# First 64 maxima as 128-row products, maxima moved within the step, sums divided at once, shift turn behind the values

## The diff under test

The first 64 maxima use `qz`, in which each head's queries stand in their half of the 128 rows and the other half is zero, and take all 128 rows of the keys. For that the rows of `kst` that no load writes are set by memsets on VectorE and GpSimd, in place of four DMAs. Eight fillings stand ahead of the first maximum, not six. In a step the order of maxima, scores and passes is another, and heads 0 and 1 change places among the maxima. VectorE takes the reciprocal of the sums and the division at unit 7, not at 8 and 9. The turn of the shift comes behind the step's values, and what uses it one unit later.

```diff
@@ -30,6 +30,7 @@
 AHEAD = UQ + LD
 HR = 51
 RB = 12
+F0 = 8
 NX = 12
 CLIP = 10000.0
 EPS = 1e-5
@@ -106,6 +107,9 @@
                 return v_raw[:, 544 * c:544 * c + 512].rearrange("p (n t) -> p n t", n=2)
             return ctx4[:, late_slot[c], :, :]
 
+        first_q = ctx.enter_context(ExitStack())
+        qz = first_q.enter_context(nc.sbuf_tensor("qz", [P, 4, T], F32R))
+        first_q.close()
         low = sb("low", [P, 4, T])
         low_pairs = low[:, :, :].rearrange("p (i e) t -> p i e t", e=2)
         accs = sb("accs", [P, T])
@@ -328,11 +332,11 @@
 
         def fill(m):
 
-            return m - m // 6 + 6 if m % 6 < 5 else None
+            return m - m // 6 + F0 if m % 6 < 5 else None
 
         def after_fill(f):
 
-            return f - 6 + (f - 6) // 5 + 2
+            return f - F0 + (f - F0) // 5 + 2
 
         def bank_of_max(n):
 
@@ -364,6 +368,10 @@
                 else:
                     eng.wait_ge(head_out, 2 * (m + 1))
 
+        def head_of_max(m):
+
+            return (1, 0, 2, 3)[m % 4]
+
         def unit_at(n):
 
             return n // 4 * 4 + (0, 2, 1, 3)[n % 4]
@@ -457,16 +465,6 @@
                 sp.dma_start(early[0:C2, first:end, CH:2 * CH],
                              a["ctxT"][first:end, P:C, :].rearrange("c p t -> p c t")).then_inc(ctx_in[n], 16)
 
-            def ones_rows():
-
-                sp.wait_ge(ones_set, 2)
-                for r in (32, 96):
-                    one = kst[r:r + 3, 0:1, 0:512].bitcast(F32)
-                    sp.dma_start(kst[r:r + 3, 0, 512:RB * 512].bitcast(F32).rearrange("p (n q) -> p n q", q=512),
-                                 one.to_broadcast([3, RB - 1, 512])).then_inc(ones_set, 16)
-                    sp.dma_start(kst[r:r + 3, 1, :].bitcast(F32).rearrange("p (n q) -> p n q", q=512),
-                                 one.to_broadcast([3, RB, 512])).then_inc(ones_set, 16)
-
             def load_ctx(slot, c):
 
                 sp.dma_start(ctx4[:, slot, 0, :], a["ctxT"][c, 0:P, :]).then_inc(ctx_in[slot], 16)
@@ -512,7 +510,7 @@
                 cols = slice(b * T, (b + 1) * T)
                 sp.wait_ge(qscr_w, 64 if q < 4 else 256)
                 if 1 <= q < 3:
-                    sp.wait_ge(qst_in, 64 * q)
+                    sp.wait_ge(qst_in, 64 * (q + 1))
                 for e in range(2):
                     sp.dma_start(qst[64 * e:64 * e + 32, to:to + 2, :].bitcast(F32),
                                  qscr1[r0:r0 + 64, :, cols].rearrange("(i e d) r t -> e (d r) i t", i=2, e=2)[e]
@@ -528,11 +526,18 @@
             load_early(1, 2, 1)
             load_early(2, 4, 2)
             load_early(4, 8, 3)
-            ones_rows()
             write_k(0)
             write_k(1)
             write_q(0)
             write_k(2)
+            sp.wait_ge(qscr_w, 64)
+            sp.wait_ge(rows_set, 5)
+            for e in range(2):
+                heads_of = qz[:, :, :].rearrange("p (i e) t -> p i e t", e=2)[:, :, e, :]
+                sp.dma_start(heads_of[64 * e:64 * e + 32, :, :].bitcast(F32),
+                             qscr1[0:64, :, 0:T].rearrange("(i e d) r t -> e (d r) i t", i=2, e=2)[e]).then_inc(qst_in, 16)
+                sp.dma_start(heads_of[64 * e + 35:64 * e + HR, :, :].bitcast(F32),
+                             qscr2[0:64, 0:T].rearrange("(i e d) t -> e d i t", i=2, e=2)[e]).then_inc(qst_in, 16)
             load_q(0)
             for c in range(3, 16):
                 write_k(c)
@@ -548,6 +553,7 @@
                 sp.wait_ge(ctx_in[slot], ctx_sem(c)[1] - 32)
                 load_ctx(slot, c)
             sp.wait_ge(stacks_in[3], 128)
+            sp.wait_ge(zero_set, 2)
             for n in range(8, 10):
                 load_block(n)
             load_q(1)
@@ -678,6 +684,11 @@
             pool.wait_ge(consts, 8)
             for c in range(16):
                 k_split(c)
+                if c == 7:
+                    pool.wait_ge(k_2, 8)
+                    for r in (32, 96):
+                        pool.memset(kst[r:r + 32, :, 8 * 512:RB * 512].bitcast(F32), 1.0).then_inc(zero_set, 1)
+                    pool.wait_ge(zero_set, 2)
             for b in range(1, B):
                 q_split(b)
 
@@ -745,7 +756,7 @@
                     to = 2 * ((q + 2) % 3)
                     for r in (32, 96):
                         pool.memset(qst[r:r + 3, to:to + 2, :].bitcast(F32), 0.0).then_inc(zero_set, 1)
-                    pool.wait_ge(zero_set, 2 * q)
+                    pool.wait_ge(zero_set, 2 + 2 * q)
                 with pool.If(clipping != 0):
 
                     for t in range(UQ):
@@ -920,6 +931,7 @@
 
             def load_first(n):
 
+                act.wait_ge(ones_set, 2 if n < 4 else 4)
                 act.wait_ge(*written(2 * n))
                 act.wait_ge(*written(2 * n + 1))
                 if n >= 4:
@@ -966,7 +978,7 @@
             act.activation(pre[:, :], epsc[:, :], ACT.Exp)
             for c in range(16, KLEAD - 1):
                 k_first(c)
-            act.wait_ge(rows_set, 8)
+            act.wait_ge(rows_set, 9)
             shift_rows(0)
             k_first(KLEAD - 1)
             for n in range(2, 6):
@@ -992,7 +1004,7 @@
                     c = v_job(q, t // 8)
                     if c is not None:
                         v_copy_half(c, t % 8 // 4)
-                if t == 59 and q + 1 < NQ:
+                if t == 60 and q + 1 < NQ:
                     shift_rows(q + 1)
 
             def root(k, half):
@@ -1125,15 +1137,19 @@
 
             early = v_raw[:, 0:8704].rearrange("p (c w) -> p c w", w=544)
             dve.memset(early[C2:C2 + 1, 0:3, CH:2 * CH], 1.0).then_inc(rows_set, 1)
-            for r in (32, 96):
-                dve.memset(kst[r:r + 3, 0, 0:512].bitcast(F32), 1.0).then_inc(ones_set, 1)
             dve.memset(wv[C2:C2 + 1, 1, :], 0.0).then_inc(rows_set, 1)
+            dve.memset(qz[:, :, :].bitcast(F32), 0.0).then_inc(rows_set, 1)
             dve.memset(shrow[:, :].bitcast(F32), 0.0).then_inc(rows_set, 1)
             dve.memset(spad[:, :, :, :], 0.0).then_inc(rows_set, 1)
-            dve.wait_ge(rows_set, 4)
+            dve.wait_ge(rows_set, 5)
             for r in (32, 96):
                 dve.memset(shrow[r:r + 3, :].bitcast(F32), 1.0).then_inc(rows_set, 1)
                 dve.memset(qst[r:r + 3, :, :].bitcast(F32), 0.0).then_inc(rows_set, 1)
+
+            def ones_rows(first, end):
+
+                for r in (32, 96):
+                    dve.memset(kst[r:r + 32, :, first * 512:end * 512].bitcast(F32), 1.0).then_inc(ones_set, 1)
 
             def norm_part(first, end):
 
@@ -1169,7 +1185,7 @@
                 if m == 0:
                     wait(dve, m_row, q - 1)
                 dve.wait_ge(max_ps, n + 1)
-                at = mxp[:, q % 2, m % 4, m % 8 // 4, m // 8:m // 8 + 1]
+                at = mxp[:, q % 2, head_of_max(m), m % 8 // 4, m // 8:m // 8 + 1]
                 dve.reduce_max(at, bank_of_max(n)[:, :], AX.X).then_inc(max_red, 1)
 
             def shift_step(q, t):
@@ -1199,12 +1215,12 @@
                     dve.wait_ge(m_clip, 2 * q + 2)
                     dve.tensor_tensor(sparts[:, :, :, 2], sres[:, :, :], sparts[:, :, :, 1],
                                       ALU.subtract).then_inc(m_3, 1)
-                elif t == 59:
+                elif t == 60:
                     dve.wait_ge(shift_ps, q + 1)
                     wait(dve, flag_set, q)
                     dve.tensor_reduce(flagf[0:1, :], shift_bank(q)[0:1, 0:P], AX.X, ALU.max,
                                       apply_absolute_value=True).then_inc(flag_abs, 1)
-                elif t == 60:
+                elif t == 61:
                     dve.wait_ge(flag_abs, q + 1)
                     if q > 0:
                         dve.wait_ge(clip_done, UQ * (q - 1) + 1)
@@ -1257,8 +1273,10 @@
             norm_scale(0, 2, 1)
             dve.wait_ge(wq_in, 32)
             dve.tensor_scalar(bqs[:, :], bq[:, :], DH ** -0.5, None, ALU.mult).then_inc(bqs_set, 1)
+            ones_rows(0, 4)
             dve.wait_ge(q_1, 1)
             dve.tensor_tensor(q_sb[:, :, 0:T], q_sb[:, :, 0:T], q1[:, :, 0:T], ALU.subtract).then_inc(q_2, 1)
+            ones_rows(4, 8)
             dve.wait_ge(x_rest, 16)
             norm_part(2, NT)
             dve.wait_ge(ln_sq, 2)
@@ -1316,9 +1334,8 @@
                 q, t = n // UQ, n % UQ
                 if n + AHEAD < NU:
                     reduce_unit(n + AHEAD)
-                if t == 8 and q > 0:
+                if t == 7 and q > 0:
                     take_sums(q - 1)
-                if t == 9 and q > 0:
                     normalise(q - 1)
                 if q + 1 < NQ:
                     shift_step(q + 1, t)
@@ -1697,13 +1714,17 @@
 
                 q, m = n // UQ, n % UQ
                 if m == 0:
-                    pe.wait_ge(qst_in, 64 * (q + 1))
+                    pe.wait_ge(qst_in, 64 * (q + 2))
                     if q > 2:
```

(35 more changed lines are left out.)

## What the kernel has to compute

```python
def _L0_xattn_ref(query, key_value, Wq, bq, Wk, bk, Wv, bv, Wo, bo):
    H, D, scale = 16, 16, 16 ** (-0.5)
    q = (query @ Wq + bq).reshape(B, Nq, H, D).transpose(0, 2, 1, 3)      # B 4, Nq 256
    k = (key_value @ Wk + bk).reshape(B, Nkv, H, D).transpose(0, 2, 1, 3) # Nkv 4096, 192 wide
    v = (key_value @ Wv + bv).reshape(B, Nkv, H, D).transpose(0, 2, 1, 3)
    attn = jnp.clip(jnp.einsum('bhqd,bhkd->bhqk', q, k) * scale, -10000.0, 10000.0)
    attn = softmax(attn)
    return jnp.einsum('bhqk,bhkd->bqhd', attn, v).reshape(B, Nq, 256) @ Wo + bo

x = x + _L0_xattn_ref(_layernorm(x), ctx_768, ...)
x = x + _L0_attn_ref(_layernorm(x), ...)
x = x + _L0_ffn_ref(_layernorm(x), ...)
```

## Where the time went without the edit

| | |
|---|---|
| time, median of 3 runs | 1235.82 us (1234.45 to 1237.55) |
| the profiled execution: time, span | 1235.44 us, 1233.7 us |
| mean granted TensorE clock | 0.935 |
| busy: TensorE, VectorE, ScalarE, GpSimd | 1099.1, 791.7, 750.1, 373.6 us |

### Profiler output for the unedited kernel

One profiled execution on the slowest core, in us unless ns is written; L12 is line 12 of the kernel. 1 busy time (PEld: TensorE's weight loads), 2 busy tenths in 40 slices (PEclk: granted clock), 3 DMA queues, 4 the chain that ended last, 5 costly groups with the idle time before them and its releaser, 6 DMA issues.

```text
span 1233.7 us, 29233 instructions
## 1 busy us (share of the span) xinstructions
PE 1099.1 (89%) x11517; PEld 709.2 (57%) x11521; DVE 791.7 (64%) x1499; ACT 750.1 (61%) x1429; POOL 373.6 (30%) x438
## 2 busy tenths in 40 slices
PE   7899888899898989989898988989889888987997
PEld 6566465565565556555555655555555554555655
DVE  3334577577777877777787777766776612594553
ACT  2111278587777878777787877765766746324432
POOL 4422355344444444444344433140000000202320
PEclk9658899899999999999999999987997989998999
DMA  8731654344454445445444444222342000000001
GB/s 205 233 111 42 190 170 144 116 141 144 128 159 135 135 141 147 134 142 150 132 145 130 148 143 120 63 66 74 104 125 58 25 27 2 1 1 2 3 1 35
DMA packets 117032, 128.66 MB, mean 104 GB/s; under 512 B 19955, under 2 KB 91126, under 8 KB 116864
## 3 DMA queue, kind: packets, MB, share of 16 engines
q1 hardware_dynamic: 111392, 120.29, 33.0%
q10 hardware_dynamic: 5472, 6.23, 2.1%
HBM read 88.42 MB, written 37.75 MB: 102 GB/s over the span
## 4 chain that ended last, share of the span: by engine, by line
PE 64%; DVE 18%; issue 9%; ACT 5%; DMA 2%; SPq 1%; ACTq 0%; POOLq 0%; POOL 0%; DVEq 0%
PE acc L1762 19%; DVE mxp L1173 12%; PE st L1722 12%; PE mx L1708 9%; PE misc L1708 4%; PE st L1570 3%; PE kps L1674 2%; DVE free_k L1408 2%; PE acc L1570 2%; ACT prob L982 1%; PE setB L2022 1%; PE kps L1570 1%; ACT prob L1070 1%; DMA kscr<-o_sb 1%; PE mx L1565 1%
## 5 line engine op out<-in xcount | busy, mean ns | idle before, releaser
L1173 DVE TENSOR_REDUCE mxp<-mx 128x1 f32<-128x512 f32 x709 | 465.6, 683 | 219.4 <-PE mx L1708 219.4
L982 ACT ACTIVATE prob<-st 128x512 f32<-128x512 f32 x704 | 385.7, 598 | 157.9 <-PE st L1722 157.1
L1722 PE MATMUL st<-qst,kst 51*128 51x256 f32 x2048 | 398.1, 304 | 9.1 <-ACT prob L982 8.8
L1722 PEld LDWEIGHTS st<-qst,kst 51*128 51x128 f32 x2048 | 316.0, 192 | 127.0 <-issue 76.8
L1708 PE MATMUL mx<-kst,qst 51*128 51x512 f32 x709 | 282.0, 457 | 47.5 <-DVE mxp L1173 31.5
L1173 DVE TENSOR_REDUCE mxp<-misc 128x1 f32<-128x512 f32 x315 | 215.1, 683 | 64.2 <-PE misc L1708 64.2
L982 ACT ACTIVATE xn<-st 128x512 f32<-128x512 f32 x320 | 176.5, 598 | 56.4 <-PE st L1722 55.7
L1762 PE MATMUL acc<-prob,v_raw 128*17 128x256 f32 x2816 | 196.2, 398 | 9.4 <-issue 5.4
L1708 PEld LDWEIGHTS mx<-kst,qst 51*128 51x128 f32 x709 | 131.3, 194 | 114.3 <-DVE mxp L1173 85.0
L1708 PE MATMUL misc<-kst,qst 51*128 51x512 f32 x315 | 137.6, 437 | 22.8 <-DVE mxp L1173 14.9
L1674 PE MATMUL kps<-w_hi,ctx_p 64*128 64x256 f32 x564 | 153.5, 315 | 0.0
(11 more groups left out here) (424 smaller groups left out, 1256.5 us busy)
## 6 DMA issues: line engine op xcount, KB each, us to landing
kst<-kscr SPq DMA_DIRECT2D x240, 128.0 KB, 2.5
kscr<-kraw SPq DMA_DIRECT2D x100, 256.0 KB, 2.6
kst<-kscr SPq DMA_DIRECT2D x240, 64.0 KB, 2.6
ctx<-in_ctxT SPq DMA_DIRECT2D x93, 128.0 KB, 2.6
ctx<-in_ctxT SPq DMA_DIRECT2D x184, 64.0 KB, 2.4
kscr<-prob SPq DMA_DIRECT2D x16, 256.0 KB, 3.6
kscr<-o_sb SPq DMA_DIRECT2D x12, 256.0 KB, 4.1
qscr<-v_raw SPq DMA_DIRECT2D x8, 256.0 KB, 2.5
```

The source lines that it names most:

```text
L982: act.activation(exps(unit_at(n)), st_bank("scores", unit_at(n))[:, :], ACT.Exp).then_inc(exp_done, 1)
L1173: dve.reduce_max(at, bank_of_max(n)[:, :], AX.X).then_inc(max_red, 1)
L1722: mm = pe.matmul(st_bank("scores", n)[:, h * T:(h + 1) * T], kst[row, j // 2, at:at + P], qst[row, 2 * (q % 3) + j // 2, :], start=True, s ...
```

## Measured

The kernel now needs 7.7% less time.

| | before | after |
|---|---|---|
| time, median | 1235.1 us (1227.6 to 1237.6) | 1138.8 us (1136.3 to 1141.7) |
| ratio, 95% interval | | 0.923 (0.918 to 0.928) |
| the profiled execution: time, span | 1235.44, 1233.7 us | 1140.12, 1138.4 us |
| mean granted TensorE clock | 0.935 | 0.952 |
| busy: TensorE, VectorE, ScalarE, GpSimd | 1099.1, 791.7, 750.1, 373.6 us | 1053.3, 810.1, 726.6, 380.4 us |

The kernel is 96.3 us faster, 7.7% by the ratio. That is 16 us under the low end of the forecast range.

The account below looks back on a forecast made before the run. TensorE was taken to bound both places: at half clock in the start, waiting for reductions in the steady steps. The sum 1235.8 - 17 - 25 - 13 = 1180.8 us was given as 1182, range 1155 to 1225.

Parts of the forecast that it names:

- The clock of the start: Start, 43 to 103 us: 128-row products may hold the clock, 23 us less; counted as 17 with DMA nearly filling the stretch.
- The order of the step: Steady steps of 3.17 us: scores and passes between the maxima cover the reduction, saving 25 of 45 us of TensorE waits.
- The division: Dividing the sums at once ends most of 20.5 us, fourteen TensorE waits for o_sb: 13 us saved.
- The turn of the shift: Turn placed behind the values: saves 2 us at most, left out of the sum.

## Review

### Why the time fell, and why the prediction was too cautious

The main cause is the new order of the step together with the exchange of two heads. Before, TensorE waited in nearly every step of four units for VectorE to reduce the first maximum, because the fourth needed its PSUM bank. With the order and heads of before put back the kernel took 1194.8 us, 56.0 more, with steps of 3.16 us for 2.88. With the old order left alone and only the reductions cut from 683 to 419 ns, the kernel before fell from 1230.6 to 1155.4 us, with steps of 2.91 us. So the wait was what made the steps long, though part of these 75 us came with a granted clock of 1.00 for 0.96 in the main loop. The changed kernel also exchanges heads 0 and 1; without that it took 1185.0 us, with steps of 3.08 us. The first maximum then ran ahead of the scores in the same half of the rows and not beside them, ScalarE began its exponentials later, and TensorE waited 0.20 us a step for it. The new order without the exchange is thus worth only 1194.8 - 1185.0 = 9.8 us. The Trainium skill, "TensorEngine Tiling (Array Packing)", Key Properties, says that different tiles can load weights and multiply in parallel; the trace agrees, with a maximum and two score halves that begin 0.01 us apart.

The other parts, each taken back alone: the padded products are worth 25.9 us, the early division 25.0, and the later turn of the shift with its later copies costs 23.1. With the order and heads, 56.0 + 25.9 + 25.0 - 23.1 = 83.8 of the 96.3 us. The remaining 12.5 us are in no single run, and each term is sure to some 10 us only, as the runs compared are from different calls. The memsets in place of the DMAs and the two more fillings ahead were not tried alone, and parts that meet need not add up.

Point by point:

- The clock of the start. Forecast: products on 128 rows hold the clock, worth 23 us, but 17 because DMA would nearly fill the stretch. Measured: 25.9 us. With 51 rows again the clock was 0.50 from 40 to 80 us, with TensorE busy for 39.9 of 40 us. With 128 rows it was 0.54 from 40 to 44 us, 0.61 to 48, and 1.00 from there to 100 us. So the products on 128 rows did not hold the clock, which fell with them too, behind 2.45 us without a matmul; they let it come back. The size was low by the limit of DMA, which did not appear: its share was 0.61 from 60 to 80 us and 0.28 in the next 20 us. The 27 us of DMA work would not have filled the 37 us of the stretch either. The Trainium skill, "TensorE: Matmul & The Clock Gate", Part 1, says that the clock is set by how busy the engine has been. By that rule alone the engine that was busy for 39.9 of 40 us should have had the full clock; the trace disagrees, and what it shows is that it matters which products the engine is busy with. Whether it is their number of rows or the alternation of 51 and 128 rows was not tried.
- The order of the step. Forecast: 25 of the 45 us of matmul waits, because VectorE and ScalarE would take part of them back. Measured: 56.0 us. This is the step that failed most. First, the 45 us were read as the ceiling. They count only the time without a matmul, 0.19 us in a step; the maximum behind it also took 0.50 us for 0.40. The step shrank by 0.29 us, which over some 235 steps is 68 us, and more than 45 was to be had. The waits of the weight loads of the same products, 76.3 + 38.1 = 114.4 us from 150 to 1000 us, are too high a measure: 39.4 + 19.4 = 58.8 us of them were left with the shorter reductions, at steps of 2.91 us. Second, the steady steps gave almost nothing back to the other engines: VectorE's four reductions start 0.60 us apart and fill 2.4 of 2.88 us, and the weight loads of scores wait 28.9 us for exponentials where they waited 36.5. That holds only with the heads exchanged; without the exchange these waits are 72.5 us.
- The division. Forecast: 13 us saved by taking it at unit 7. Measured: 25.0 us, with the reciprocal at unit 8 and the division at unit 9 again. The waits removed were counted nearly rightly (15.3 us of them return). In the profiled executions the whole difference is 22.0 us, of which 20.1 is TensorE's idle time; what makes the further 5 us of waits stays open.
- The turn of the shift. Forecast: at most 2 us saved, left out. Measured: 23.1 us lost. The forecast counted the wait that goes and not the one that comes. The turn itself starts hardly later behind the values, as ahead of them it waits 0.60 us for VectorE. But the change also moves ScalarE's two copies of the turned rows by one unit, behind one more exponential, and ScalarE waits 0.76 us for the scores of that one. The first scores of the next group need both copies, of 0.6 us each. The timeline of ScalarE after shows it:

```profile
231.09 0.60 ACT L994 ACTIVATE prob<-st 128x512 f32<-128x512 f32 x1 [0.76 <-PE st L1743]
231.71 1.20 ACT L906 ACTIVATE qst<-st 3x512 fp32r<-3x512 f32 x2
```

  and TensorE's next scores start at its end, after 1.48 us idle:

```profile
232.97 0.39 PE L1743 MATMUL st<-qst,kst 51*128 51x256 f32 x1 [1.48 <-ACT qst L906]
```

  With the turn and the copies put back, the copies start 1.2 us earlier in the group and the fifteen waits fall from 22.2 to 0.2 us. The main loop gets 28.9 us shorter, more than the waits: its mean granted clock rises from 0.96 to 0.99 and TensorE's busy time falls by 18.2 us.

The direction was right. Three gains were cut short and one loss missed. The forecast said 1182 us; the gains measured one by one, 25.9, 56.0 and 25.0, would have given 1128, and with the loss 1151.

### What to carry to other kernels

Where a ring of buffers joins two engines, put the producer's long independent work between the fill of a bank and its next use, and check at the same time that neighbours still stand in different halves of the rows: the new order with the old heads had steps of 3.08 us, against 3.17 before and 2.88 with both. The wait ahead of matmuls (45 us) understated what this wait cost and the wait of the weight loads (114 us) overstated it; a pair of starts of the same instruction a step apart gave the cost. When work is moved behind something, ask who uses its result next and what stands in that engine's queue. Look at the granted clock behind a wait of TensorE too: here it fell behind eight of fifteen waits of 1.5 us, and that adds to what the waits cost.

### What the runs showed of the hardware that was not expected

- A TensorE that is busy all the time can stay at half clock (1.2 GHz) for 40 us and more: products on 51 rows between fp32 products on 128 rows did so at 0.50, and products on 128 rows in their place brought 1.00 (2.4 GHz) within some 8 us. In the main loop products on 51 rows run at 1.00 for most of the time (mean 0.96); there two stand in the two halves of the rows at once.
- The clock can fall behind short waits of a TensorE that is otherwise nearly always busy. In the kernel after, eight of the fifteen waits of 1.5 us for ScalarE's copies were followed within 3 us by a fall from 1.00 to 0.50, and in the kernel before six of the fourteen waits of up to 1.5 us for the division. With the turn and copies put back the waits at the change of group are at most 0.9 us, and from 193 to 868 us the mean clock is 1.00. In the kernel before with reductions over half of the columns they are 0.95 us, and the mean of the main loop is 1.00 too. No run changes these waits alone, so that they bring the falls is argued from where the falls stand.
- A copy by ScalarE of 3 partitions x 512 takes 0.59 us, as long as an exponential of 128 x 512 (0.60 us). A small copy on the way between groups is not a small one.
- Half the columns took a reduction from 683 to 419 ns, so by an estimate from these two widths about 155 ns of it (2 x 419 - 683) do not depend on the width.
